# Regrouping the last tile's spectra and inverse transforms, and the folding of MLP weights

**Profile.** How to read it: one execution, slowest core, us unless ns; L and a number is a source line. 1 busy time by engine, 2 the same in 40 slices (tenths; PEclk the granted TensorE clock), 3 DMA queues, 4 the chain that set the end, 5 groups by cost and what they waited for, 6 DMA issues and landing times.

```text
span 967.2 us, 13034 instructions
## 1 busy us (share of the span) xinstructions
PE 938.0 (97%) x4334; PEld 701.4 (73%) x4334; DVE 653.2 (68%) x1105; ACT 416.9 (43%) x708; POOL 236.4 (24%) x200
## 2 busy tenths in 40 slices
PE   7999999999998999999999999999998999999995
PEld 5988888888887887888888887884555555555553
DVE  7978888988886665313322347567677688688686
ACT  5523223232334435223532345445435545545546
POOL 1400000001110002700360054005942433433432
PEclk9999999999999999999999999999999999999998
DMA  7122121025864001110210012121113003002002
GB/s 287 68 107 109 66 109 43 25 105 198 300 240 154 12 1 44 44 44 1 87 71 16 22 66 69 33 82 66 44 44 131 1 1 130 0 0 88 1 0 88
DMA packets 26592, 72.48 MB, mean 75 GB/s; under 512 B 2864, under 2 KB 5808, under 8 KB 25520
## 3 DMA queue, kind: packets, MB, share of 16 engines
q1 hardware_dynamic: 21936, 55.10, 15.7%
q0 software_dynamic: 4608, 16.78, 4.9%
HBM read 50.90 MB, written 20.97 MB: 74 GB/s over the span
## 4 chain that ended last, share of the span: by engine, by line
PE 80%; DVE 6%; POOL 5%; ACT 4%; issue 3%; DMA 1%; ACTq 0%; SPq 0%; DVEq 0%; POOLq 0%
PE ps L1539 23%; PE ps L1541 23%; PE ps L1540 23%; PE ps L1712 6%; PE ps L1713 6%; POOL act_h L661 1%; POOL arena L665 1%; DVE praw L1416 1%; ACT praw L924 1%; DMA ev<-wT_d 1%; DMA stage<-spill_g 0%; DVE hid L1165 0%; DVE words L1332 0%; DVE wrk L1426 0%; ACT L992 0%
## 5 line engine op out<-in xcount | busy, mean ns | idle before, releaser
L1416 DVE SCALAR_TENSOR_TENSOR praw<-ps,gus,praw 128x512 f32<-128x512 f32 x264 | 182.8, 744 | 54.5 <-PE ps L1713 51.1
L1165 DVE TENSOR_TENSOR hid<-act_h,hid 128x512 fp32r<-128x512 f32 x64 | 55.0, 860 | 183.5 <-ACT hid L785 183.5
L1539 PE MATMUL ps<-rhs,arena 128*128 128x512 f32 x416 | 162.2, 390 | 0.6 <-DVE rhs L1357 0.6
L1540 PE MATMUL ps<-rhs,arena 128*128 128x512 f32 x416 | 162.0, 389 | 0.0
L1541 PE MATMUL ps<-rhs,arena 128*128 128x512 f32 x416 | 161.9, 389 | 0.0
L1712 PE MATMUL ps<-x,gu 128*128 128x512 f16 x352 | 135.3, 384 | 4.8 <-DVE x L1363 2.2
L1713 PE MATMUL ps<-x,gu 128*128 128x512 f16 x352 | 133.4, 379 | 0.0
L760 ACT ACTIVATE ev<-ps 128x512 f32<-128x512 f32 x96 | 56.7, 597 | 142.5 <-PE ps L1541 120.1
L1539 PE MATMUL ps<-arena 128*128 128x512 f32 (+1 forms) x224 | 113.4, 506 | 4.7 <-DVE arena L1092 2.9
L779 ACT ACTIVATE act_h<-ps,consts 128x512 f32<-128x512 f32 x64 | 43.9, 685 | 162.2 <-PE ps L1541 161.0
L1539 PE MATMUL ps<-hid,arena 128*128 128x512 f32 x256 | 100.9, 394 | 3.1 <-DVE hid L1165 3.1
(11 more groups left out here) (193 smaller groups left out, 1698.7 us busy)
## 6 DMA issues: line engine op xcount, KB each, us to landing
raw_w<-w_d POOLq DMA_DIRECT2D x32, 512.0 KB, 5.3
stage<-xT_d SPq DMA_DIRECT2D x4, 1024.0 KB, 4.8
spill_t<-wrk SPq DMA_DIRECT2D x8, 512.0 KB, 3.1
spill_g<-ev SPq DMA_DIRECT2D x8, 512.0 KB, 3.7
spill_u<-wrk SPq DMA_DIRECT2D x8, 512.0 KB, 2.6
stage<-spill_t SPq DMA_DIRECT2D x4, 1024.0 KB, 5.9
stage<-spill_u SPq DMA_DIRECT2D x8, 512.0 KB, 3.6
stage<-spill_g SPq DMA_DIRECT2D x8, 512.0 KB, 4.5
```

The lines of the kernel that those rows point to most:

```text
L1165: tt(hid[:, j % 2, 1], act_h[:, :], hid[:, j % 2, 0].bitcast(F32), ALU.subtract).then_inc(dve_b, VB.step(f"lo{j}"))
L1416: stt(acc(j, i), ps[:, bank[first][name, j, g]], gus[:, 2 * j + i, g:g + 1], acc(j, i), ALU.mult, ALU.add).then_inc(dve_c, VC.step(f"{name ...
L1539: nc.tensor.matmul(o, w_h, x_h, start=first, stop=False)
L1540: nc.tensor.matmul(o, w_h, x_l, start=False, stop=False)
```

**Old kernel.**

- time, median of 3 runs: 969.35 us (968.04 to 969.59)
- profiled execution, its own time: 968.99 us
- its span: 967.2 us
- TensorE busy: 938.0 us (97%)
- VectorE busy: 653.2 us (68%)
- ScalarE busy: 416.9 us (43%)
- GpSimd busy: 236.4 us (24%)
- chain that ended last: TensorE 80%, VectorE 6%, GpSimd 5%, ScalarE 4%
- first MLP tile, 292 to 376 us: TensorE busy 80.81 of 84.00, VectorE 54.45, ScalarE 39.30, GpSimd 0.00
- first FFN tile, 652 to 735 us: TensorE busy 77.52 of 83.00, VectorE 60.50, ScalarE 38.11, GpSimd 50.26
- second FFN tile, 735 to 808 us: TensorE busy 71.20 of 73.00, VectorE 57.83, ScalarE 40.64, GpSimd 27.30

**Computes.**

```
x_hat = fft(x) + cumsum(conj(fft(x Wq)) * fft(x Wk) * fft(x Wv))
s, g  = fft(x Ws), fft(x Wt)
t     = conj(s) * x_hat
h     = relu([Re t, Im t] @ W1 + b1) @ W2 + b2              # "MLP", 1024 -> 2048 -> 1024
y     = real(ifft(x_hat + g * complex(h) - s * t))
x1    = layernorm(x + y)
z     = silu(x1 @ Wgate) * (x1 @ Wup) @ Wdown               # "FFN", FP4 weights, 512 -> 1408 -> 512
out   = layernorm(x1 + z / rms(z))
```

**Modification.** In the last spectra (tile NT) GpSimd keeps the products, `z_i` and `zu_i`; `z_r` with the sign and mask of row 0 (`zr`), `zu_r` (`zur`) and one fix of row 0 (`zfix0`) go to VectorE. The tables of the first FFN tile are written anew. The inverse transforms come after blocks 8, 9 and 10 as 1, 2 and 1 of them (before 1, 1 and 2). The last statistics and the last square root move behind the next operand or behind the first evacuation of the second FFN tile. In the first MLP tile ScalarE makes the high parts of weights behind the block's hidden step and one block later, VectorE's sums and low parts also move one block on, and three of the eleven decodings come after the tile's last operand.

```diff
@@ -158,17 +158,21 @@
     (DVE_LAST if _s >= 2 else DVE_EXTRA.setdefault(14, [])).extend(f"{n}{_s}" for n in ("rstd", "norm"))
 
 
-POOL_C = {1: Z_STEPS[:3], 2: Z_STEPS[3:6], 3: Z_STEPS[6:10], 5: Z_STEPS[10:13], 6: Z_STEPS[13:16], 7: Z_STEPS[16:]}
-IFFT_AFTER = {8: [0], 9: [1], 10: [2, 3]}
+Z_SHARED = [n for n in Z_STEPS if n[:-1] in ("z_rr", "z_ii", "z_ri", "z_ir", "z_i", "zu_i")]
+POOL_C = {1: Z_SHARED[:2], 2: Z_SHARED[2:5], 3: Z_SHARED[5:6], 5: Z_SHARED[6:9], 6: Z_SHARED[9:]}
+BETWEEN = (2, 5, 6)
+Z_MADE = ("zfix0", "zur1")
+IFFT_AFTER = {8: [0], 9: [1, 2], 10: [3]}
 ACT_C_EARLY = {j + 1: [f"odd{s}" for s in IFFT_AFTER[j]] for j in IFFT_AFTER}
 ACT_C_LATE = {4: ["zhi0"], 7: ["zhi1"]}
 ACT_C_END = [f"std{s}" for s in range(KT)]
 DVE_C_EARLY = {j + 1: [f"{n}{s}" for s in IFFT_AFTER[j] for n in ("y_lo", "y_hi", "stat", "aggr")] for j in IFFT_AFTER}
-DVE_C_LATE = {5: ["zlo0"], 8: ["zlo1"]}
-DVE_C_END = [f"{n}{s}" for s in range(KT) for n in ("rstd", "norm")]
+DVE_C_EARLY[NI] = [n for n in DVE_C_EARLY[NI] if n not in ("stat3", "aggr3")]
+DVE_C_LATE = {2: ["zr0"], 3: ["zur0", "zfix0"], 5: ["zlo0"], 6: ["zr1", "zur1"], 7: ["zlo1"]}
+DVE_C_END = ["stat3", "aggr3"] + [f"{n}{s}" for s in range(KT) for n in ("rstd", "norm")]
 
 GU_CONVERT, DN_DECODE, DN_SPLIT = 3, 4, 5
-GU_DECODE = {12: range(2), 13: range(2, 5), 14: range(5, 8), 15: range(8, NI)}
+GU_DECODE = {12: range(1), 13: range(1, 4), 14: range(4, 8), NH: range(8, NI)}
 
 
 def b_names():
@@ -181,6 +185,7 @@
             pe.append(f"w2_{j - 1}")
         pe += PE_EXTRA.get(j, [])
         act += [f"relu{j}", f"hi{j}"] + (["tev2", "tev3"] if j == 0 else []) + ACT_EXTRA.get(j, [])
+        dve += ["zr0", "zur0", "zfix0"] if j == 4 else ["zr1", "zur1"] if j == 8 else []
         dve += [f"lo{j}"] + DVE_EXTRA.get(j, [])
     pe += ["tr2", "tr3", f"w2_{NH - 1}"]
     act += [f"rhi{k}" for k in range(KT)]
@@ -540,9 +545,10 @@
 
             sp.wait_ge(pe_b, PB.at(NT - 1, "tr3"))
             load_ug(NT - 1, 0)
-            sp.wait_ge(pool_b, GB.at(NT, Z_DONE[0]))
+            sp.wait_ge(dve_b, VB.at(NT, Z_MADE[0]))
             load_ug(NT - 1, 1)
-            sp.wait_ge(pool_b, GB.at(NT, Z_DONE[1]))
+            sp.wait_ge(pool_b, GB.at(NT, "zu_i1"))
+            sp.wait_ge(dve_b, VB.at(NT, Z_MADE[1]))
             load_x1(1)
 
             def load_residual(t):
@@ -615,6 +621,8 @@
                 if name[:-1] == "z_rr":
                     pool.wait_ge(act_b, AB.at(t, "tev3"))
                     pool.wait_ge(ld_g, (t - 1) * 32 + 16 * p + 16)
+                    if t is NT and p:
+                        pool.wait_ge(dve_b, VB.at(t, "zfix0"))
                     if p == 0:
                         pool.wait_ge(st_x1[2], stored(t - 1))
                         pool.wait_ge(st_x1[3], stored(t - 1))
@@ -632,6 +640,7 @@
                     after("z_i")
                     tt(Tr, m0, m1, ALU.subtract).then_inc(pool_b, did())
                 elif name[:-1] == "zu_i":
+                    after("z_i")
                     pool.wait_ge(ld_u, (t - 1) * 32 + 16 * p + 16)
                     tt(Ti, Ti, ui, ALU.add).then_inc(pool_b, did())
                 elif name[:-1] == "zu_r":
@@ -668,11 +677,10 @@
 
                 for j in range(NI):
                     steps = beside.get(j, [])
+                    between = steps[:1] if j in BETWEEN else []
                     if j:
-                        gated(t, j - 1, steps[:1] if len(steps) > 1 else [])
-                        if len(steps) > 1:
-                            steps = steps[1:]
-                    spectra(NT, steps)
+                        gated(t, j - 1, between)
+                    spectra(NT, steps[len(between):])
 
             ffn(0, POOL_C)
             gated(0, NI - 1)
@@ -808,7 +816,9 @@
 
 
             def zhi(t, p):
-                act.wait_ge(pool_b, GB.at(t, Z_DONE[p]))
+                act.wait_ge(pool_b, GB.at(t, f"zu_i{p}" if t is NT else Z_DONE[p]))
+                if t is NT:
+                    act.wait_ge(dve_b, VB.at(t, Z_MADE[p]))
                 act.wait_ge(pe_b, PB.at(t - 1, "ifft3"))
                 nc.scalar.activation(zz[:, 0, 2 * p:2 * p + 2], wrk[:, 2 * p:2 * p + 2], ACT.Copy
                                      ).then_inc(act_b, AB.step(f"zhi{p}"))
@@ -845,11 +855,10 @@
                 for k in range(KT):
                     nc.scalar.activation(rhs[:, 0, k], stage[:, k], ACT.Copy).then_inc(act_b, AB.step(f"rhi{k}"))
 
-            def mlp(t, before, after, beside=lambda j: None, behind=lambda j: None):
+            def mlp(t, before, after, behind=lambda j: None):
                 if before:
                     t_out(t, (0, 1))
                 for j in range(NH):
-                    beside(j)
                     if before or j:
                         relu_step(t, j)
                         hidden_step(t, j)
@@ -860,18 +869,15 @@
                     behind(j)
                 after(t)
 
-            def fold_beside(j):
-                for n in range(EARLY + 2 * j - 2, EARLY + 2 * j):
+            def first_behind(j):
+                for n in range(EARLY + 2 * j - 4, EARLY + 2 * j - 2):
                     if EARLY <= n < N_BW:
                         fold_high(n)
-
-            def first_beside(j):
-                fold_beside(j)
                 if j == 3:
                     act.wait_ge(ld_idft, 16)
                     nc.scalar.activation(arena[:, SLOT_IDFT], praw[:, 0], ACT.Copy).then_inc(i_hi, 1)
 
-            mlp(0, False, next_operand, first_beside)
+            mlp(0, False, next_operand, first_behind)
             act.wait_ge(dve_a, VA.at(NT - 1, "ux_i1"))
             act.wait_ge(st_t, stored(2 * NT))
             act.wait_ge(st_u, stored(2 * NT))
@@ -907,7 +913,7 @@
                 down_high(j)
 
             mlp(NT - 1, True, lambda t: transposed_hi(lambda k: 6 + k % 2, pe_b, lambda n: PB.at(t, n), AB, act_b),
-                behind=decoded_values)
+                decoded_values)
 
 
             def first_part(t, j, first):
@@ -1000,9 +1006,9 @@
                         before_gate(t, j, first)
                     after_gate(t, j, first)
 
-            def ffn_head(t, end):
-
-                for j in range(end + 1):
+            def ffn_head(t, end, start=0):
+
+                for j in range(start, end + 1):
                     before_gate(t, j, False)
                     if j < end:
                         after_gate(t, j, False)
@@ -1017,11 +1023,13 @@
             t_out(NT, range(KT))
             ffn(0, True, 0)
             next_from_ring(0, True)
-            extra(NT, ACT_C_END, True)
+            extra(NT, ACT_C_END[:-1], True)
+            before_gate(1, 0, False)
+            extra(NT, ACT_C_END[-1:], True)
             act.wait_ge(warmed, 1)
             nc.scalar.activation(warm[:, :], consts[:, C_EPS:C_EPS + 1], ACT.Silu).then_inc(warmed, 1)
             act.wait_ge(warmed, 2)
-            ffn_head(1, TURN)
+            ffn_head(1, TURN, 1)
             with act.Fori(1, NT - 1) as t:
                 ffn(t, False, TURN)
                 next_from_ring(t, False)
@@ -1311,6 +1319,21 @@
                     nc.vector.tensor_scalar(y, y, mv[:, s, 0:1], rstd[:, s:s + 1], ALU.subtract, ALU.mult
                                             ).then_inc(dve_b, step)
 
+            def last_spectrum(name, p):
+                Tr, Ti, m0, m1 = wrk[:, 2 * p], wrk[:, 2 * p + 1], wrk[:, 4], wrk[:, 5]
+                step = VB.step(f"{name}{p}")
+                if name == "zr":
+                    dve.wait_ge(pool_b, GB.at(NT, f"z_ii{p}"))
+                    stt(m0, m1, neg[p], m0, ALU.mult, ALU.add).then_inc(dve_b, step)
+                elif name == "zur":
+                    dve.wait_ge(pool_b, GB.at(NT, f"z_i{p}"))
+                    dve.wait_ge(ld_u, (NT - 1) * 32 + 16 * p + 16)
+                    dve.wait_ge(dve_b, VB.at(NT, f"zr{p}"))
+                    tt(Tr, m0, stage[:, 0], ALU.add).then_inc(dve_b, step)
+                elif name == "zfix":
+                    dve.wait_ge(pool_b, GB.at(NT, f"zu_i{p}"))
+                    tt(Ti[0:1], m1[0:1], stage[0:1, 1], ALU.add).then_inc(dve_b, step)
+
             def spectrum_lo(t, p):
 
                 dve.wait_ge(act_b, AB.at(t, f"zhi{p}"))
@@ -1321,6 +1344,8 @@
                 for n in names:
                     if n[:-1] == "zlo":
                         spectrum_lo(t, int(n[-1]))
+                    elif n[:-1] in ("zr", "zur", "zfix"):
+                        last_spectrum(n[:-1], int(n[-1]))
                     else:
                         normalize(t, n[:-1], int(n[-1]), last)
 
@@ -1371,11 +1396,11 @@
                 after(t)
 
             def fold_beside(j):
+                for n in range(EARLY + 2 * j - 4, EARLY + 2 * j - 2):
+                    if EARLY <= n < N_BW:
+                        fold_rest(n)
                 for n in range(EARLY + 2 * j - 2, EARLY + 2 * j):
                     if EARLY <= n < N_BW:
-                        fold_rest(n)
```

(4 more changed lines are left out.)

**Outcome.** New time over old: 0.9912, so faster.

The changed kernel takes 960.83 us (960.49 to 960.95, 4 executions) against 969.47 us (968.04 to 970.39, 4 executions): a ratio of 0.9912, 95% interval 0.9900 to 0.9924, or 8.6 us less.

The account below looks back on a forecast made before the run. TensorE, busy 97% of the span, was taken to bound the kernel, so only its stalls could be won: 0.8 + 0.9 + 1.4 + 0.7 + 1.0 + 0.6 - 0.9 = 4.5 us less, 964.9 us, range 962.0 to 968.2.

Parts of the forecast that it names:

- folding a block later in the first MLP tile only uses slack there: First MLP tile: moving the fold of the weights one block later only uses slack; no gain was counted for it.
- The forecast's rival: VectorE waits for shared spectra and late first-MLP-tile folds; new stalls of 7 us exceed the gains, 972 us; slower: chance 0.05.
- The decodings: First MLP tile: the decodings leave the way of the next operand, 0.6 us won.
- GpSimd's low part and the first down product: First FFN tile: six spectral steps leave GpSimd; of TensorE's waits of 1.12 and about 0.4 us, 0.8 won together.
- The low part of the spectrum: First FFN tile: it is ready before the inverse transform, which takes away a wait of 1.4 us.
- ScalarE's copy of the second half of the spectra: First FFN tile: spectra end a block earlier, so the copy no longer waits before block 8's evacuations, 0.9 us won.
- The end of the first FFN tile: Less normalisation before the next operand, 0.7 us; table load out of the first evacuation's way, 1.0 us.
- VectorE's added work: First FFN tile: five more VectorE operations between blocks and possible waits for GpSimd partly reach TensorE, 0.9 us lost.
- the terms of the first FFN tile: Gains of 0.8, 0.9, 1.4, 0.7 and 1.0 us there, less 0.9 us for VectorE's added operations.

**Why the prediction was wrong.**

**The main cause, which the forecast did not have**, is that the fold of the MLP weights (their sums, high parts and low parts) was moved in the first MLP tile. With the fold alone moved, the kernel went from 968.24 to 964.60 us; with the fold alone put back into the changed kernel, it took 964.36 instead of 960.83 us. Before, ScalarE made the high parts of two weight blocks in front of the relu of hidden block 1, and it stood 4.48 us for sums that VectorE could not make yet; relu, high part, low part and so TensorE's second product came late. TensorE stood for 2.61 us. With nothing moved but ScalarE's high parts behind the relu, the kernel took 965.41 us and the gap was 0.62 us; with them still in front but one block later, 964.68 us and no gap.

How much of it is the gap and how much the clock is less sure. In the two traces the move is worth 4.5 of 8.1 us, of which 2.76 us are the later start of the product, for the gap, and 1.69 us its longer run, 4.41 instead of 2.72 us, at half the clock. With the fold put back the gap was 2.52 us, the clock stayed at 1.00, and the first MLP tile took 3.12 us more. Among the executions with the same mean granted clock, 0.997, the kernel before took 967.4 us on average (8 executions) and the kernel with the fold alone moved 964.4 us (3): 3.1 us. The 3.5 to 3.6 us of the medians lie between these 3.1 us and the 4.5 us of the pair of traces, as they would if the clock fell there in some executions.

**The step that failed** is that folding a block later in the first MLP tile only uses slack there; it was put at nothing, and it was worth 3.6 us by itself. There is slack in when the folded weights are needed (block 4, far off), but none in what stands behind their making in ScalarE's list, the relu of block 1. The waits that the forecast priced were those of the FFN tile and of the next operand. TensorE's longest single wait in the whole kernel, 2.61 us for the low part of hidden block 1, was not among them. The forecast's rival had the fold's place as a risk of new stalls, the other way round. The central forecast, 4.5 us less, was half of the 8.6 measured, and the range, which began at 962.0 us, did not reach down to 960.83.

**The decodings** leave the way of the next operand: forecast 0.6 us, the wait of TensorE for the operand's low part. With the fold moved already, moving the last three decodings behind that operand shortened the first MLP tile from 88.00 to 87.08 us. The mechanism was right, the size a third too small. With both moved and the first FFN tile as before the kernel took 963.10 us, against 968.11 for the kernel before: 5.0 us, more than all that was forecast.

**GpSimd's low part and the first down product**, forecast 0.8 us for two gaps of 1.12 and 0.4, because six spectral steps leave GpSimd: the first gap is 0.73 us now, the second is gone, 0.8 together. The profile puts the first down to issue, but GpSimd's low part ends at 666.57 us and the product starts at 666.67, and after the change at 661.33 and 661.43. Not all of 1.12 could go: GpSimd still has to wait for ScalarE's high part between its two steps.

**The low part of the spectrum** in front of the first inverse transform, forecast 1.4 us: the wait of 1.44 us is gone, and a new one of 0.27 us for GpSimd's low part stands shortly before, where GpSimd's last spectral step now stands in front of a hidden block's product. The first two lines are the changed kernel's gaps at the first down product and there; the other three stand at the end of the tile and behind it:

```profile
661.43 0.47 PE L1566 MATMUL ps<-arena 128*128 128x512 f32 x1 [0.73 <-issue]
...
699.96 0.47 PE L1566 MATMUL ps<-arena 128*128 128x512 f32 x1 [0.27 <-POOL arena L674]
...
726.00 0.38 PE L1739 MATMUL ps<-x,gu 128*128 128x512 f16 x1 [0.31 <-DVE x L1388]
729.72 0.39 PE L1739 MATMUL ps<-x,gu 128*128 128x512 f16 x1 [0.33 <-ACT praw L930]
732.18 0.39 PE L1739 MATMUL ps<-x,gu 128*128 128x512 f16 x1 [0.57 <-DVE praw L1443]
```

**ScalarE's copy of the second half of the spectra**, forecast 0.9 us because it no longer sits in front of block 8's evacuations. From the first gate product to the first transposition TensorE gained 2.33 us; the gaps named so far make 0.39 + 0.41 + 1.44 - 0.27 = 1.97 of them, so this term was worth at most about 0.4 us: less than half of the forecast. The copy (1.04 us at 698.37 us) now stands in front of the evacuations of the block before.

**The end of the first FFN tile**, forecast 0.7 + 1.0 us: from the first transposition to the second tile's first gate product it is 2.52 instead of 3.66 us (1.14 won), and from there to the product that waited for ScalarE's first evacuation 3.72 instead of 4.54 (0.82 won). The sizes differ, the sum of 1.96 is near the forecast 1.7.

**VectorE's added work**, forecast 0.9 us against: the loss is there, but elsewhere. The added steps between the blocks cost little: in the trace VectorE stood idle 1.18 us twice for GpSimd, and no gap of TensorE over 0.3 us followed. It is at the second tile's start that VectorE is late: the last statistics now stand behind the operand, in front of the four normalisations, and its first sum starts 731.38 - 726.00 = 5.38 us behind the tile's first gate product, before 738.85 - 734.34 = 4.51 us. TensorE waits 0.57 us at 732.18 and falls back by 1.96 - 0.89 = 1.07 us in all. Taken together the terms of the first FFN tile were forecast as 3.9 us and measured as 2.33 + 0.89 = 3.2 us.

**A loss that no term had**: from the second MLP tile's start to the first gate product the changed kernel takes 0.54 us longer. In the last MLP tile VectorE's steps last up to 1.8 us instead of 0.7 while GpSimd works on spectra, in both kernels, and the low part of a hidden block falls into that time:

```profile
586.06 1.78 DVE L1173 TENSOR_TENSOR hid<-act_h,hid 128x512 fp32r<-128x512 f32 x1
...
593.15 0.69 DVE L1173 TENSOR_TENSOR hid<-act_h,hid 128x512 fp32r<-128x512 f32 x1
```

The Trainium skill, "SBUF — State Buffer", section "Who interferes with whom", says that only the port pair which VectorE shares with GpSimd causes contention, as an exclusive lock, and that a VectorE instruction with two SBUF inputs contends with a GpSimd instruction that reads SBUF. By that rule, the trace agrees: this step reads two operands in SBUF and takes 1.78 against 0.69 us. Up to the second products of hidden blocks 5, 6 and 7 of that tile TensorE falls 1.68 us behind its pace of 5.44 us a block, before 1.12 us, which is the whole difference. Whether that is scatter of the contention or a price of the change stays open. Six kernels with the first FFN tile as before, the kernel before among them, took 276.7 to 277.3 us for this part; the two with the changed one took 277.47 and 277.55 us.

**What to carry to other kernels.**

An instruction's slack is not only how long its result can wait, but also what stands behind it in its engine's list: work for later blocks, put in front of the step that feeds TensorE now, costs nothing until its own input is late, as it was here where one stage hands over to the next. Before pricing a move, ask the trace for what released the longest wait in every stage that the diff touches, also in the hunk that looks harmless. A TensorE gap at such a place may cost more than its length: in one of the two traces with this gap the product behind it ran at half the clock.

**What the runs showed of the hardware.**

The eight traces hold four stretches of some 4 us at a granted clock of 0.50, 1.2 GHz, while TensorE had work, one each in four kernels. Each began within 1.5 us of the end of a wait of TensorE: 2.61 us long in the kernel before, 1.83 us in the changed kernel, 2.06 us with the fold alone moved and 2.07 us with twelve matmuls added; the last three began in the first 20 us. Waits of the same size were also followed by none: 2.52 us with the fold put back, 1.84 us with the fold one block later and still in front. At half clock one product took 4.41 instead of 2.72 us, 1.7 us more, in the middle of the kernel; at its start, where TensorE waits for VectorE anyway, no clear loss is seen at 287 us: the second product of the first hidden block starts at 286.92 to 287.73 us in the three traces with such a stretch and at 286.34 to 287.79 us in the five without. The Trainium skill, "TensorE: Matmul & The Clock Gate", section "What's actually happening", tells of exactly two states, 1.2 and 2.4 GHz, and of an observation that does not start anew with the kernel, so that the same kernel varies from run to run. On the two states the trace agrees (0.50 and 1.00), and of two gaps of about the same length at the same place one had the fall and one did not.

The kernels that keep the gap scatter more than those without: 966.86 to 970.34 us in 18 executions of the kernel before and 963.25 to 966.92 in 6 with the fold put back, against 964.16 to 964.79 (fold alone), 964.62 to 965.09 (one block later, still in front), 963.05 to 963.16 (fold and decodings) and 960.49 to 960.95 (the changed kernel), 4 or 5 executions each. A fall of the clock behind the gap in some of the executions would do that. Of every execution the mean granted clock is known, and 4 us at half clock are 0.002 of it. In the 27 executions of the kernel before it lay between 0.993 and 0.997; the eight at 0.997 took 967.4 us on average, the four at 0.993 took 968.84 to 969.26. With the fold put back the execution at 0.997 took 963.25 us, the one at 0.992 took 966.92. In the 18 executions without the gap it was 0.995 or more. But the mean does not say where the clock fell, and it holds the kernel's end as well, where TensorE has no more work. The kernel whose gap was filled with matmuls does not fit: its 10 executions took 966.75 to 968.91 us, three of them at a mean clock of 0.994. So it stays argued that the gap brings the fall.
